# Moving transfers and buffers of an eight-core layer kernel, with gate and up weights converted in DRAM ahead of use

## The edit

1. At the start, VectorE converts the second half of the first weight matrix before the statistics of block 0. GpSimd waits for input block 2, 3 or 4 to land before it issues the weight loads that follow it in its queue.
2. The early conversions in DRAM begin two token tiles later (six fewer are made ahead of the feed-forward branch; the d_w3 ones left over come later), and the attention's units begin two points later.
3. The form G12 of the up projections gets a home of its own in the upper quarter of s_tm, instead of s_stA, which is also the source of the stores to d_hid. The first gated output of the second half no longer waits for the last such store.
4. The input x is loaded into the w3 output buffers s_oo ahead of use and added by the instruction that scales the w3 result. The later sum has two terms, three sets of two buffers, and one addition per tile instead of two.
5. Gate and up weights (wf_in, 11 slabs of 2 MB) are converted to bf16 in DRAM (d_wf, 11 slabs of 1 MB) in 44 pieces, issued behind pairs of the second half, and the gate and up units read d_wf. The queue waits for all 84 pieces of w3, w_out and gate and up weights before the first w3 slab.

```diff
--- before.py
+++ after.py
@@ -98,6 +98,7 @@
     d_hid = [dint(f"d_hid{r}", [128, 16 * 2048], BF16) for r in range(2)]
     d_w3 = dint("d_w3", [8, 128, 4096], BF16)
     d_wo = dint("d_wo", [128, 8 * D], BF16)
+    d_wf = dint("d_wf", [11, 128, 4096], BF16)
     d_h2 = dint("d_h2", [3, 4, 128, 2048], BF16)
     d_gtab = dint("d_gtab", [H, GL], F32)
     d_grep = dint("d_grep", [H, 128, GL], F32)
@@ -175,6 +176,7 @@
     tA = {f: s_stA[:, i * 512:(i + 1) * 512] for i, f in enumerate(("G12", "B11", "B21", "B22"))}
     tB = {f: s_stB[:, i * 512:(i + 1) * 512] for i, f in enumerate(("T1", "T3"))}
     t1, t2, t3 = (s_tm[:, i * 512:(i + 1) * 512] for i in range(3))
+    g12_up = s_tm[:, 1024:1536].bitcast(BF16)[:, 0:512]
     s_ksp = [sb(st1, f"s_ksp{i}", [128, NSP * 512], BF16) for i in range(2)]
     s_qu = [sb(st1, f"s_qu{i}", [128, 256], BF16) for i in range(2)]
     s_qT = sb(st1, "s_qT", [128, 2 * 128], BF16)
@@ -260,8 +262,7 @@
     hq = s_hatt[:, :].rearrange("p (j h q t) -> p j h q t", j=11, h=2, q=4)
     HT = [{f: s_HT[:, i * 5632:(i + 1) * 5632].rearrange("p (j t) -> p j t", j=11) for f, i in at.items()}
           for at in ({"T1": 3, "T2": 0, "T4": 1}, {"T1": 2, "T2": 4, "T4": 5})]
-    trio = [[s_ps[0][:, :], s_ps[1][:, :], s_hatt[:, 18 * OWN:19 * OWN].bitcast(F32)],
-            [s_hatt[:, c * OWN:(c + 1) * OWN].bitcast(F32) for c in (19, 20, 21)]]
+    duo = [[s_ps[0][:, :], s_ps[1][:, :]]] + [[s_hatt[:, c * OWN:(c + 1) * OWN].bitcast(F32) for c in (k, k + 1)] for k in (18, 20)]
     dsum = {f: s_SD[:, i * 1408:(i + 1) * 1408] for i, f in enumerate(("S1", "S2", "S4"))}
     wd = [s_slab[:, 5632:11264], s_slab[:, 0:5632]]
     rl = [x[:, :] for x in s_rl] + [s_slab[:, 11264:12288].bitcast(F32)]
@@ -328,7 +329,7 @@
     q_wo, q_gT, q_xnb, q_r1 = sem("q_wo"), [sem(f"q_gT{i}") for i in range(2)], sem("q_xnb"), sem("q_r1")
     q_wd = [sem(f"q_wd{i}") for i in range(2)]
     q_rl, q_os = [sem(f"q_rl{i}") for i in range(7)], [sem(f"q_os{i}") for i in range(7)]
-    q_pa, q_pb, q_ps, v_ps = sem("q_pa"), sem("q_pb"), sem("q_ps"), sem("v_ps")
+    q_pl, q_ps, v_ps = [sem(f"q_pl{i}") for i in range(3)], sem("q_ps"), sem("v_ps")
     t_stat, t_gm, t_f, t_h, t_p = sem("t_stat"), sem("t_gm"), sem("t_f"), sem("t_h"), sem("t_p")
     t_qk, t_av, t_o, t_sr = sem("t_qk"), sem("t_av"), sem("t_o"), sem("t_sr")
     t_tr, t_gt, t_pt = sem("t_tr"), sem("t_gt"), sem("t_pt")
@@ -412,7 +413,7 @@
     points = [p for p in range(n_points) if p not in quiet]
     n_used = len(points)
     points += range(n_points, n_points + 32)
-    base = [3 + u * (n_used - 3) // NU for u in range(NU)]
+    base = [5 + u * (n_used - 5) // NU for u in range(NU)]
     att_v, att_t, att_a, att_s = {}, {}, {}, {}
 
     def put(table, point, what, u):
@@ -1039,11 +1040,11 @@
 
         cast(0)
         narrow(0)
+        narrow(1)
         v.wait_ge(q_cst, 16)
         variance(0)
         center(0)
         scaled(0)
-        narrow(1)
         narrow(2)
         narrow(3)
         cast(1)
@@ -1194,17 +1195,17 @@
             v.wait_ge(t_f, tg(r, oc, 1))
             v.wait_ge(a_f, 32 * r + oc + 1)
             if r and oc == 0:
-                v.wait_ge(q_spA, spA[31])
+                v.wait_ge(a_h, a_out(31, "C22"))
             F = in_place(0, oc // 2)
             for b in range(2):
-                dst = F["B2" + "12"[b]] if oc & 1 else (tA["G12"] if b else F["B11"])
+                dst = F["B2" + "12"[b]] if oc & 1 else (g12_up if b else F["B11"])
                 v.scalar_tensor_tensor(dst, p_f[1][:, b * 512:(b + 1) * 512], cst(C_S2 + oc),
                                        si[oc & 1][:, b * 512:(b + 1) * 512], ALU.mult, ALU.mult).then_inc(v_f, 1)
 
         def forms_up(r, j):
             v.wait_ge(v_f, 2 * (32 * r + 2 * j + 1) + 2)
             F = in_place(0, j)
-            forms(n_up(r, j), F["B11"], tA["G12"], F["B21"], F["B22"], F)
+            forms(n_up(r, j), F["B11"], g12_up, F["B21"], F["B22"], F)
 
         def forms_h(g):
             i = g % 32
@@ -1270,6 +1271,8 @@
             v.wait_ge(v_e, 5 * g + 2)
             if i:
                 v.wait_ge(a_h, a_out(g - 1, "C22"))
+            else:
+                v.wait_ge(v_t, n_up(r, 16))
             v.tensor_add(t3, X, t2).then_inc(v_e, 1)
             if i == 16:
                 rebuild(r, "T4", "T2")
@@ -1350,15 +1353,10 @@
             v.wait_ge(v_ws, 4 * p + 2)
             v.tensor_sub(wsum["S4"], a12, wsum["S2"]).then_inc(v_ws, 1)
 
-        def partial_sum(m):
-            tile = m // 2
-            a, b, c = trio[tile & 1]
-            if m % 2 == 0:
-                v.wait_ge((q_pa, q_pb)[tile & 1], 48 * (tile // 2 + 1))
-                v.tensor_add(a, a, b).then_inc(v_ps, 1)
-            else:
-                v.wait_ge(v_ps, m)
-                v.tensor_add(a, a, c).then_inc(v_ps, 1)
+        def partial_sum(tile):
+            a, b = duo[tile % 3]
+            v.wait_ge(q_pl[tile % 3], 32 * (tile // 3 + 1))
+            v.tensor_add(a, a, b).then_inc(v_ps, 1)
 
         def unit(n):
             p, th = n // 2, n & 1
@@ -1376,8 +1374,6 @@
                 t0 = th * 1024 + (int(what[2]) - 1) * 512
                 v.tensor_mul(hatt[:, c, t0:t0 + 512], sg[("C11", "C22", "C12", "C21").index(what)], src).then_inc(v_g, 1)
 
-            if 2 <= n <= 17:
-                partial_sum(2 * (n - 2) + 1)
             if n == 18:
                 v.wait_ge(q_ps, 16 * 16)
             if n == NFU - 1:
@@ -1388,13 +1384,13 @@
             v.wait_ge(v_g, vu(n, "C11u"))
             if n == 2 * 8:
                 for i in range(4):
-                    v.wait_ge(q_o1[i], 16 * 4)
+                    v.wait_ge(q_o1[i], 32 * 4)
             out("C11", s_pc[0][1][:, :])
             both("C22", "P7", "P5", Z, s_pc[1])
             v.wait_ge(v_g, vu(n, "C22u"))
             out("C22", s_pc[1][1][:, :])
             if 1 <= n <= 16:
-                partial_sum(2 * (n - 1))
+                partial_sum(n - 1)
             if n == 0:
                 x_forms(1)
             if th and p < 10:
@@ -1514,9 +1510,9 @@
                     residual(3)
                 i = n_w3 & 3
                 v.wait_ge(t_p, G + 1)
-                if n_w3 >= 4:
-                    v.wait_ge(q_o1[i], 16 * (n_w3 // 4))
-                v.tensor_scalar(s_oo[i][:, :], p_f[G & 1][:, :], cst(C_S3 + oc), None, ALU.mult).then_inc(v_p, 1)
+                v.wait_ge(q_o1[i], 32 * (n_w3 // 4) + 16)
+                v.scalar_tensor_tensor(s_oo[i][:, :], p_f[G & 1][:, :], cst(C_S3 + oc), s_oo[i][:, :],
+                                       ALU.mult, ALU.add).then_inc(v_p, 1)
                 n_w3 += 1
                 if f == 1 and oc != 6:
                     (norm2 if oc & 1 else residual)(oc // 2)
@@ -1808,12 +1804,16 @@
             g.dma_start(x323[b & 1], x_in.ap()[b]).then_inc(q_x[b & 1], 16)
 
         load_x(2)
+        g.wait_ge(*x_at(2))
         load_wm(4)
+        load_x(3)
+        g.wait_ge(*x_at(3))
         load_wm(5)
-        load_x(3)
         load_wm(6)
+        load_x(4)
+        g.wait_ge(*x_at(4))
         load_wm(7)
-        for b in range(4, NB):
+        for b in range(5, NB):
             load_x(b)
         g.wait_ge(v_w, 8)
 
@@ -1844,12 +1844,16 @@
             cs = slice(k * 1024, (k + 1) * 1024)
             g.dma_start(d_wo.ap()[:, cs], wout_in.ap()[:, cs]).then_inc(q_cw, 16)
 
+        def convert_wf(k):
+            cs = slice(k % 4 * 1024, (k % 4 + 1) * 1024)
+            g.dma_start(d_wf.ap()[k // 4][:, cs], wf_in.ap()[k // 4][:, cs]).then_inc(q_cw, 16)
+
         def convert_h2(k):
             cs = slice(k % 2 * 1024, (k % 2 + 1) * 1024)
             g.dma_start(d_h2.ap()[k // 8][k // 2 % 4][:, cs], hq_in[1].ap()[k // 8][k // 2 % 4][:, cs]).then_inc(q_ch, 16)
 
         n_early = 0
-        for k in range(N_HALO + 1, 4 * NB):
+        for k in range(N_HALO + 3, 4 * NB):
             b, tt = tiles[k]
             g.wait_ge(t_gm, gm_first[b] + 8 * (tt + 1))
             late = k >= 4 * NB - 6
@@ -1861,7 +1865,7 @@
                 n_early += 1
             if late:
                 up(0, k - (4 * NB - 6))
-        n_w3c = n_early - 24
+        n_w3c, n_wo = n_early - 24, 0
         for r in range(2):
             for oc in range(0 if r else 6, 32):
                 up(r, oc)
@@ -1871,11 +1875,16 @@
                 if (n < 12 or n >= 20) and n_w3c < 32:
                     convert_w3(n_w3c)
                     n_w3c += 1
-                elif 33 <= n < 41:
-                    convert_wo(n - 33)
-
-        g.wait_ge(q_cw, 16 * 40)
-        srcs = [(d_w3, i) for i in range(8)] * 2 + [(wf_in, i) for i in range(11)]
+                if 36 < n < 45 or n > 49:
+                    for _ in range(2 if n < 60 else 4):
+                        if n_wo < 8:
+                            convert_wo(n_wo)
+                        elif n_wo < 52:
+                            convert_wf(n_wo - 8)
+                        n_wo += 1
+
+        g.wait_ge(q_cw, 16 * 84)
```

(42 more changed lines are left out.)

## The computation

```python
def attn(x, ...):                       # xn2 and weights omitted where plain
    xn = rmsnorm(x, norm1_scale)
    q, k, v = split(xn @ w_qkv)         # 16 heads of 64
    scores over 44 offsets (0..32, 48, 64, ..., 1536), pos_bias, softmax, weighted v
    gate = sigmoid(xn @ w_gate + b_gate)
    x = x + out * gate @ w_out
    xn2 = rmsnorm(x, norm2_scale)
    return x + silu(xn2 @ w_ffn_gate) * (xn2 @ w_ffn_up) @ w_ffn_down      # 1024 -> 2816 -> 1024

def ffn(x, ...):                        # ternary weights, 1024 -> 4096 -> 4096 -> 4096 -> 1024
    h = silu(x @ w1 * w1_s) * (x @ w2 * w2_s)
    h = gelu(h @ h1 * h1_s)
    h = gelu(h @ h2 * h2_s)
    return h @ w3 * w3_s

xn = layernorm(x)
x = x + attn(xn) + ffn(xn)
```

## Baseline

| what | value |
| --- | --- |
| time, median of 3 runs | 3249.06 us |
| profiled execution, its own time | 3250.01 us |
| span of its slowest core (core 2) | 3248.4 us |
| spans of all cores | 3216.9 to 3248.4 us |
| granted TensorE clock, by core | 0.986 to 0.990 |
| PE busy | 3127.9 us (96%) |
| DVE busy | 2073.2 us (64%) |
| ACT busy | 1024.7 us (32%) |
| software queue q0, share of 16 engines' span | 40.7% |
| HBM read and written | 606.03 and 121.40 MB |

### Profiler output for the unedited kernel

One profiled execution on the slowest core, in us unless ns is written; L12 is line 12 of the kernel. 1 busy time (PEld: TensorE's weight loads), 2 busy tenths in 40 slices (PEclk: granted clock), 3 DMA queues, 4 the chain that ended last, 5 costly groups with the idle time before them and its releaser, 6 DMA issues.

```text
span 3248.4 us, 47153 instructions; the slowest of 8 cores (3216.9 to 3248.4 us)
## 1 busy us (share of the span) xinstructions
PE 3127.9 (96%) x15800; PEld 1434.3 (44%) x15800; DVE 2073.2 (64%) x2690; ACT 1024.7 (32%) x1855; POOL 226.3 (7%) x429
## 2 busy tenths in 40 slices
PE   5989999999999999999999999999999999999999
PEld 2434444444444444444444444444444444444444
DVE  4334188867775777767887777667777113477773
ACT  2544333432332233233443323222333000244420
POOL 0001000010100011100001000000000000000000
PEclk8999999999999999999999999999999999999999
DMA  8966766678877577876667776767666765677454
GB/s 229 229 134 154 161 128 130 116 144 151 170 152 203 170 144 148 156 164 130 119 123 145 160 155 136 174 198 151 139 146 129 271 226 162 150 186 194 113 142 138
DMA packets 253001, 517.13 MB, mean 159 GB/s; under 512 B 37968, under 2 KB 156128, under 8 KB 243808
## 3 DMA queue, kind: packets, MB, share of 16 engines
q0 software_dynamic: 61200, 235.43, 40.7%
q1 hardware_dynamic: 188912, 268.21, 28.0%
q10 hardware_dynamic: 2656, 10.49, 1.0%
HBM read 606.03 MB, written 121.40 MB: 224 GB/s over the span
## 4 chain that ended last, share of the span: by engine, by line
PE 77%; DMA 9%; DVE 7%; issue 4%; ACT 2%; SPq 0%; DVEq 0%; ACTq 0%; POOLq 0%
PE p_f L754 40%; PE p_f L730 11%; PE p_gm L622 7%; PE p_f L964 6%; DMA s_hatt<-x_in 2%; PE p_f L849 2%; PE p_o L808 2%; PE p_f L908 1%; DMA d_o<-s_hatt 1%; PE p_sr L849 1%; DVE s_acc L1129 1%; DMA d_g<-s_gs 1%; PE p_o L908 1%; PE p_o L849 1%; DMA s_slab<-wm_in 1%
## 5 line engine op out<-in xcount | busy, mean ns | idle before, releaser
L754 PE MATMUL p_f<-s_F,s_slab 128*128 128x512 bf16 x4784 | 1057.3, 380 | 6.1 <-DVE s_slab L1230 5.6
L754 PEld LDWEIGHTS p_f<-s_F,s_slab 128*128 128x128 bf16 x4784 | 460.4, 98 | 551.8 <-issue 11.4
L754 PE MATMUL p_f<-s_F,s_blk 128*128 128x512 bf16 x2384 | 540.6, 383 | 6.7 <-DVE s_F L1191 3.4
L622 PE MATMUL p_gm<-s_wm,s_xa 128*128 128x512 bf16 x1408 | 314.9, 386 | 40.3 <-ACT s_kv L1569 28.3
L754 PEld LDWEIGHTS p_f<-s_F,s_blk 128*128 128x128 bf16 x2384 | 230.2, 98 | 277.2 <-issue 18.7
L730 PE MATMUL p_f<-s_blk,s_slab 128*128 128x512 bf16 x944 | 224.6, 383 | 10.9 <-DVE s_stA L1201 7.5
L622 PEld LDWEIGHTS p_gm<-s_wm,s_xa 128*128 128x128 bf16 x1408 | 138.8, 99 | 215.6 <-issue 56.1
L964 PE MATMUL p_f<-s_R,s_slab 128*128 128x512 bf16 x1024 | 222.9, 380 | 2.3 <-DMA s_R<-d_hid 2.3
L1669 ACT ACTIVATE s_stA<-s_tm,s_cst 128x512 bf16<-128x512 f32 x188 | 134.4, 720 | 275.0 <-DVE s_tm L1280 186.1
L1129 DVE TENSOR_REDUCE s_acc<-s_prod 128x256 f32<-128x1792 f32 x64 | 207.2, 3238 | 0.0
L1263 DVE TENSOR_TENSOR s_tm<-p_f,s_tm 128x512 f32<-128x512 f32 x64 | 44.2, 691 | 205.3 <-PE p_f L754 195.7
(11 more groups left out here) (225 smaller groups left out, 3691.9 us busy)
## 6 DMA issues: line engine op xcount, KB each, us to landing
s_slab<-h_in POOLq DMA_DIRECT2D x156, 512.0 KB, 6.5
s_ksp<-d_kv SPq DMA_DIRECT2D x192, 256.0 KB, 6.2
s_blk<-h_in POOLq DMA_DIRECT2D x76, 512.0 KB, 7.5
s_slab<-w_in POOLq DMA_DIRECT2D x54, 512.0 KB, 6.0
s_F<-d_frm SPq DMA_DIRECT2D x10, 1920.0 KB, 18.5
d_hid<-s_stA SPq DMA_DIRECT2D x32, 512.0 KB, 3.5
s_slab<-d_w POOLq DMA_DIRECT2D x16, 1024.0 KB, 9.6
d_frm<-s_stA SPq DMA_DIRECT2D x30, 384.0 KB, 4.1
```

The source lines that it names most:

```text
L622: mm = t.matmul(p_gm[gi & 3][:, :], xa3[p][:, kc, tt * 128:(tt + 1) * 128], wm3[m][:, kc, :], start=(kc == 0), stop=(kc == 7))
L754: mm = t.matmul(bank, wt[:, j * 128:(j + 1) * 128], s_F[i // 16][form][:, j * 512:(j + 1) * 512], start=(start and j == 0), stop=(j == 15) ...
```

## Expected

The prediction took TensorE to bound the kernel, busy for 3127.9 of 3248.4 us, with some 120 us idle. It summed 3249 - 15 - 5 - 7 - 14 + 6 = 3214 us, range 3195 to 3237 us.

## On the chip

The edit hardly moved the run time (+0.21%).

Over 20 runs each, the changed kernel took 3259.88 us (median) and the kernel before 3255.69 us. The ratio is 1.0021, with a 95% interval of 1.0013 to 1.0029. The forecast was 3214 us, a ratio of 0.989.

A forecast was written before the change was run, and what follows sets the result against it.

The forecast's parts named there:

- Units: Gate and up units: one term and one addition fewer, third buffer set, slabs at half the bytes; credited 14 us.
- Conversions: Behind the second half's pairs: 44 conversions share the queue bringing weights, and weight matrix 7 may come late; charged 6 us.
- Start: Kernel start: spacing weight loads and dropping six early conversions thins DMA traffic; about half of 28.3 us credited, 15 us.
- First queries: Attention's start: beginning two points later should remove the 5.3 us wait for the first queries; 5 us in the sum.
- Border of the halves: Border of the two token halves: G12's new home removes the 6.8 us wait for a store; 7 us in the sum.
- The rival of the forecast: Second half's pairs: crowded software queue lands deep-weight quarters late in some 25 pairs, 50 us, about 3258 us; no chance given.

## Review

### Why the forecast was wrong

**What happened.** A gain of 1.1% was forecast, and the kernel became 0.2% slower. The main cause is the conversion of the gate and up weights in DRAM: it costs TensorE 17 to 23 us behind the second half's pairs and at the start of w3, and it brings the gate and up units nothing that the two-term sum had not brought (16.4 us with both, 16.0 us with the sum alone). Timed, the change without its conversions (the spacing at the start, the later attention, the new home of G12, the two-term sum) took 3232.4 us against 3247.4 before (ratio 0.9951, interval 0.9933 to 0.9969). The conversions without the rest left the time where it was (1.0013, interval 0.997 to 1.0056). Both together came out at 1.0021 (1.0013 to 1.0029). From 0.9951 to 1.0021 is 0.70%, some 23 us; the two ratios were not measured side by side, so the traces are the second witness (stretches between the same weight loads, as the mean of the eight cores of one execution). From pair 8 of the second half to the end of w3 the conversions cost 23.4 us beside the two-term sum, 17.0 us beside the three-term sum, and 19.2 us when added to the kernel before.

**Units, forecast 14 us for four measures together: the size was right, the reading was not.** Before, VectorE stood 16.2 us for the transfers of x and TensorE 16.7 us for VectorE. With the two-term sum alone the units gained 16.0 us, with halved slabs alone 16.3 us, with both 16.4 us, with neither 0.8 us. A wait can be ended once. With bf16 slabs VectorE waits for no transfer though it still adds three terms, while the slabs' share of the DMA engines' time falls from 23.1% to 12.1% in 150 us of the units; the other way takes the transfer of x out of that stage. The forecast put all into one sum and so never asked which part was still needed once the other was there.

**Conversions, forecast a charge of 6 us: the step that failed.** The forecast reasoned that TensorE hardly waits in that stretch, named late weight blocks as the danger, and charged 6 us. The conversions cost 17 to 23 us. The danger named was real and too small in the sum, and it was not the only one.

The weights share the conversions' queue. On core 4 between 1905 and 2545 us their blocks of 512 KB landed after 7.8 and 8.5 us (medians for s_slab and s_blk) in place of 6.0 and 6.6. VectorE, which makes sums of these blocks, waited for them 35.8 us a core in place of 15.5 from pair 8 of the second half to w3 (means of eight cores). It waited 33.1 and 33.4 us in the two other kernels with the conversions in the same places, and 10.9 us in the changed kernel without them. Core 1, VectorE's waits for them between 1905 and 2545 us, before the change:

```profile
DVE s_slab L1230 <- DMA s_slab<-h_in: 10.9, 3, 3.9
...
DVE s_blk L1230 <- DMA s_slab<-h_in: 9.5, 5, 2.5
...
DVE s_slab L1230 <- DMA s_blk<-h_in: 4.1, 2, 3.0
```

And after the change:

```profile
DVE s_blk L1231 <- DMA s_slab<-h_in: 22.9, 6, 6.3
...
DVE s_slab L1231 <- DMA s_blk<-h_in: 15.3, 4, 4.5
...
DVE s_slab L1231 <- DMA s_slab<-h_in: 4.9, 4, 1.5
```

On this core ScalarE waited for no store there, and from pair 8 to w3 it still took 22.5 us longer.

The other queue's transfers came later too. The store of a pair's hidden outputs must land before ScalarE writes the same buffer for the next pair. On core 3 after the change, the waits of ScalarE and of PE between 2400 and 2530 us:

```profile
ACT L1665 <- DMA d_hid<-s_stA: 19.0, 1, 19.0
...
PE p_f L755 <- ACT s_stA L1665: 14.6, 1, 14.6
```

The same core in two stretches around it (busy PE, PEld, DVE, ACT, POOL, then granted clock, DMA share, GB/s), after the change:

```profile
2410.00:2460.00 50.00, 41.41 (x217) 19.23 (x215) 32.44 (x39) 11.86 (x28) 7.85 (x15) 0.94 1.02 154
2460.00:2490.00 30.00, 23.96 (x115) 10.66 (x116) 13.61 (x19) 7.99 (x12) 4.19 (x8) 0.82 0.60 122
```

And before the change:

```profile
2410.00:2460.00 50.00, 50.00 (x272) 23.48 (x270) 36.86 (x45) 14.95 (x30) 4.22 (x8) 1.00 0.70 149
2460.00:2490.00 30.00, 30.00 (x164) 14.13 (x163) 22.83 (x25) 11.41 (x22) 1.58 (x3) 1.00 0.53 101
```

The DMA engines went from 0.70 to fully busy while four pieces a pair were converted. ScalarE waited 19.0 us for the store, TensorE idled 14.6 us, and after the idle time its granted clock read 0.94 and 0.82 in place of 1.00, part of the time on the lower of its two levels (1.2 in place of 2.4 GHz). This is the most striking wait, but the smaller part: ScalarE waited 7.6 us a core for such stores from pair 8 to w3. With the three-term sum put back and the conversions kept it waited 0.7 us, and that stretch still lost 14.0 us.

How it adds up for TensorE: from pair 8 to w3 it idled 20.3 us a core in place of 6.4. Of the 13.9 us more, 7.4 stand behind ScalarE's copies of attention keys (2.2 of such waits are there without the conversions), 2.9 behind the writes that a store held up, and 1.9 behind ScalarE's copies of gated attention outputs. The other 6 us of the loss are not idle time; on core 3 the granted clock was lower after the wait. What made ScalarE late for the keys no run separates. Followed back by up to 40 us through what released each instruction, 9.0 of the 20.3 us lead to the landing of a deep weight block (0.2 of 6.4 before) and 2.1 to that of a hidden store.

The stores go by the hardware queue, the conversions by GpSimd's software queue. The Trainium skill, page "DMA: Bandwidth & Descriptors", section "SWDGE vs HWDGE vs iDMA", says that the two feed different queues inside each DMA engine, which the engine serves in turn, and that a cast during a transfer can be issued from GpSimd only. The trace agrees with the first as far as it goes, since stores by SyncE landed 1.4 to 1.7 times later with more traffic on GpSimd's queue (d_hid 3.5 to 6.0 us, d_frm 4.1 to 5.7 us); the order of serving it does not show. The second no run here shows.

**Is it the burst or the bytes?** Spreading the burst did not help. When the 16 pieces of the last four pairs were issued earlier, one a pair behind pairs 21 to 36 of the 64, the loss from pair 24 of the second half to w3 went from 9.3 to 0.1 us, and the time did not fall (ratio 1.0034 against the changed kernel's 1.0021). From up step 8 to pair 7 of the second half it lost 13.8 us instead of 3.6, on core 3 around a store of forms (d_frm) that ScalarE waited 26.2 us for. Why pairs 20 to 27 of the second half took two pieces each at almost no cost (1.8 us in the changed kernel) and pairs 8 to 15 lost 8 us is not separated by any run; the latter also store forms and fetch keys and values.

**The w3 stage, not in the sum at all: 9.4 us lost.** Conversions alone lost 6.1 us there, the preload of x alone 5.0 us, neither of them nothing (-0.3). The conversions' part is in the first tile, where TensorE waits for hidden values to be loaded: 5.9 us a core in place of 2.5, and 2.9 us where the last four pairs converted nothing. GpSimd waited 15.0 us for the last conversions before it issued a w3 slab, but only 0.1 us a core of TensorE's waits there are for such a slab. The preload's part comes later: VectorE waits for x, which is loaded while 8 MB of hidden values (four loads of 2,048 KB by ScalarE's queue, median landing 27.6 us) come in, and TensorE waits 2.7 us a core for VectorE. In the forecast, x left the units; where it went to was not priced.

```profile
POOL s_slab L1895 <- DMA d_wf<-wf_in: 15.0, 1, 15.0
...
DVE s_oo L1514 <- DMA s_oo<-x_in: 36.8, 2, 31.5
```

These are waits of GpSimd (2400 to 2600 us) and VectorE (2600 to 2650 us) after the change, core 4.

**Start, forecast 15 us: 7.8 us.** The lead was 11.4 us by the fourth block of tokens and fell back over that block by 12.5 us; on core 4 one store of keys and values took 33.88 us there, and TensorE waited 16.6 us behind it. Of the old waits of that kind 9 us went away one block later. Half of the credited gain was a wait that moved. On another chip the same code led by 9.5 to 11.4 us. No run separates the spacing of the loads from the six fewer conversions.

```profile
119.96 33.88 DMA d_kv<-s_kv
```

That is the longest piece of the chain of waits between 100 and 170 us (start us, us), after the change.

**First queries, forecast 5 us: nothing.** PE waited 5.3 us before and 6.6 us after. The transfers still begin only when the first stage has stored its last tile, so two points more of distance did not bring them.

**Border of the halves, forecast 7 us: right, and partly given back.** The wait of 6.8 us is gone and the first eight up steps of the second half are 6.9 us shorter. The stretch from there to pair 7 loses 3.6 us, nearly all of it in the later up steps. TensorE's waits behind the two instructions that write s_tm, which now also holds G12, grew (1450 to 1700 us on the slowest cores: behind ScalarE's from 0.8 to 2.3 us, behind VectorE's from none to 1.8 us). That the shared buffer is their cause is argued, not tested, as the attention's two points came with it in all runs.

**Sum.** Forecast: -15 - 5 - 7 - 14 + 6 = -35 us. In the traces: -7.8 at the start, +3.4 in half 1, -6.9 + 3.6 up to pair 7 of half 2, +19.6 to w3, +9.4 in w3, -16.4 in the units and -0.2 after them, together +4.7 us. The +3.4 of half 1 is within what equal code differs by. The rival of the forecast (conversions make deep weight blocks late in some 25 pairs and cost 50 us, giving about 3258 us) was the right kind of loss, for its largest part on the right transfers, at less than half the size. That its 3258 us lies near the measured 3259.88 is luck: its gains were too large as well, 41 us against 24 (7.7 us up to pair 8 of the second half and 16.4 in the units).

### What to carry over

When two parts of a change aim at one wait, price each alone and both together: the second may only bring its cost. Work moved "behind" a stretch in which the bounding engine hardly waits is free only if the transfers of that stretch have slack; look at how long the engines that feed the bounding one already wait for transfers there (here VectorE, for weight blocks), for a single buffer whose store must land before the next write, and at how far the DMA engines are from full. And for every transfer that leaves a stage, write down the stage that receives it.

### What the runs showed of the hardware that was not expected

A queue's count can hide work: the gate and up slabs took 23.1% of the DMA engines' time in a stretch of 150 us when read as f32 and cast, and 12.1% as bf16, with the same 864 packets of 6.29 MB by the queue's count, which is that of the bytes written. The bytes read are twice as many as f32 and the share is 1.9 times, so a cost of the cast itself is not shown. And a queue can delay another one's single transfer by far more than the median tells: the d_hid stores went from 3.5 to 6.0 us in the median, while one of them held ScalarE for 19.0 us.
